# One shared unit ahead of the first expert and two behind the last in a mixture-of-experts kernel

**Trace summary.** One profiled execution on the slowest core, in us unless ns is written; L12 is line 12 of the kernel. 1 busy time (PEld: TensorE's weight loads), 2 busy tenths in 40 slices (PEclk: granted clock), 3 DMA queues, 4 the chain that ended last, 5 costly groups with the idle time before them and its releaser, 6 DMA issues. The chain is left out here.

```text
span 1501.9 us, 21397 instructions; the slowest of 8 cores (1474.2 to 1501.9 us)
## 1 busy us (share of the span) xinstructions
PE 1390.2 (93%) x7324; PEld 641.8 (43%) x7324; DVE 604.1 (40%) x1205; ACT 288.6 (19%) x423; POOL 230.1 (15%) x238
## 2 busy tenths in 40 slices
PE   4999999998998999999999999999999999977793
PEld 2443344543334444444444444444444444433331
DVE  5520057875444244244235353422243222522456
ACT  4642201130101111211210111112211222010122
POOL 5510011352000010010010101000100001163436
PEclk9999999999999999999999999999999999997897
DMA  6999894548400283194184838411570224999833
GB/s 204 305 345 344 240 198 149 184 137 209 94 14 18 75 174 85 64 172 81 63 181 86 178 75 155 105 61 66 130 157 29 77 68 112 199 221 243 223 113 140
DMA packets 62095, 216.76 MB, mean 144 GB/s; under 512 B 6208, under 2 KB 6208, under 8 KB 54464
## 3 DMA queue, kind: packets, MB, share of 16 engines
q0 software_dynamic: 17824, 100.92, 34.2%
q1 hardware_dynamic: 44192, 114.79, 22.7%
HBM read 203.61 MB, written 87.70 MB: 194 GB/s over the span
## 5 line engine op out<-in xcount | busy, mean ns | idle before, releaser
L317 PE MATMUL ob<-sall,SG 128*128 128x512 bf16 x1024 | 236.7, 385 | 19.5 <-DVE acc L825 7.9
L825 DVE TENSOR_TENSOR acc<-acc,ob 128x512 f32<-128x512 f32 x288 | 187.5, 687 | 10.3 <-PE ob L317 9.7
L317 PEld LDWEIGHTS ob<-sall,SG 128*128 128x128 bf16 x1024 | 98.4, 99 | 151.5 <-issue 43.7
L268 POOL DMA_DIRECT2D eall<-we x48 | 25.6, 559 | 849.4 <-PE h1pb L317 838.1
L317 PE MATMUL h1pb<-n2fm,sall 128*128 128x512 bf16 x512 | 124.3, 387 | 28.1 <-DMA sall<-ws 19.4
L317 PE MATMUL ob<-eall,GT 128*128 128x512 bf16 x592 | 133.8, 379 | 0.0
L787 DVE TENSOR_TENSOR SG<-sg,h2pb 128x512 bf16<-128x512 f32 x64 | 44.0, 688 | 217.9 <-PE h2pb L317 207.6
L317 PE MATMUL avp<-n1tm,pt 128*128 128x512 bf16 x512 | 121.7, 383 | 3.2 <-DVE x2t L567 3.2
L317 PE MATMUL stp<-n1fm,afm 128*128 128x512 bf16 x512 | 123.4, 384 | 0.0
L317 PE MATMUL h2pb<-n2fm,sall 128*128 128x512 bf16 x512 | 123.0, 384 | 0.0
L317 PE MATMUL h1pa<-n2fm,sall 128*128 128x512 bf16 x512 | 120.9, 379 | 0.6 <-DVE SG L787 0.6
(11 more groups left out here) (125 smaller groups left out, 1395.9 us busy)
## 6 DMA issues: line engine op xcount, KB each, us to landing
eall<-we POOLq DMA_DIRECT2D x48, 1024.0 KB, 20.8
xs<-zrow SPq DMA_DIRECT2D x10, 3380.0 KB, 31.0
ys<-ysb SPq DMA_DIRECT2D x37, 512.0 KB, 2.7
xr<-x SPq DMA_DIRECT2D x32, 512.0 KB, 5.5
sall<-ws POOLq DMA_DIRECT2D x10, 1536.0 KB, 37.8
xst<-xs SPq DMA_DIRECT2D x39, 260.0 KB, 2.8
ys<-zrow SPq DMA_DIRECT2D x16, 512.0 KB, 13.2
x2s<-x2t SPq DMA_DIRECT2D x16, 512.0 KB, 2.9
```

The source lines that it names most:

```text
L268: E(eng, lambda e, o=out_ap, i=in_ap, ss=s: e.dma_start(out=o, in_=i).then_inc(ss, 16))
L317: return lambda e: e.matmul(out, lhsT, rhs, start=start, stop=stop, skip_group_check=True)
L825: bank_free[k] = put("vector", lambda e, a=a, k=k: e.tensor_add(a, a, ob[k][:]), "dve")
```

**Starting point.**

| | us |
|---|---|
| Time, median of 3 runs | 1503.94 (1502.02 to 1506.3) |
| The profiled execution: its time | 1503.78 |
| The profiled execution: span of its slowest core, 7 | 1501.9 |
| Spans of cores 0 to 3 | 1482.7, 1478.1, 1474.2, 1477.0 |
| Spans of cores 4 to 6 | 1480.8, 1494.6, 1484.2 |
| TensorE busy, core 7 | 1390.2 (93% of the span) |
| VectorE / ScalarE / GpSimd busy, core 7 | 604.1 / 288.6 / 230.1 |

**Computes.**

```python
def _layernorm(x, axis=-1, eps=1e-5):
    m = jnp.mean(x, axis=axis, keepdims=True)
    v = jnp.var(x, axis=axis, keepdims=True)
    return (x - m) / jnp.sqrt(v + eps)
...
    def _L0_attn_ref(x, w_lhs, w_rhs):
        lhs = x * w_lhs
        rhs = x * w_rhs
        scores = jnp.einsum('nsd,ntd->nst', lhs, rhs)
        attn = jax.nn.softmax(scores, axis=2)
        return jnp.einsum('nst,ntd->nsd', attn, x)

    def _L0_ffn_ref(x, w12, w3, shared_w1, shared_w2, shared_w3, router_w, expert_bias):
        ...
        shared = jax.nn.silu(xf @ shared_w1.T) * (xf @ shared_w2.T) @ shared_w3.T
        scores = jax.nn.sigmoid(xf @ router_w.T)
        _, top_idx = jax.lax.top_k(scores + expert_bias, TOP_K)
        mask = jax.nn.one_hot(top_idx, N_EXPERTS, dtype=xf.dtype).sum(axis=-2)
        gates = scores * mask
        h12 = jnp.einsum('td,ehd->teh', xf, w12)
        h1, h2 = jnp.split(h12, 2, axis=-1)
        h = jax.nn.silu(h1) * h2 * gates[:, :, None]
        routed = jnp.einsum('teh,edh->td', h, w3)
        return (shared + routed).reshape(b, s, d)
...
    x = x + _layernorm(_L0_attn_ref(_layernorm(x, axis=-1), L0_attn_w_lhs, L0_attn_w_rhs), axis=-1)
    x = x + _layernorm(_L0_ffn_ref(_layernorm(x, axis=-1), ...), axis=-1)
```

**Modification.** Unit 0 alone now runs ahead of expert 0, then unit 1, expert 1, and so on to unit 7, expert 7, unit 8, unit 9. The lower rows are gathered during unit 7, the upper rows during unit 8, each behind unit 8's addition to its tile, and unit 9 waits for them. Piece 9 goes to slot 1 behind unit 7, piece 10 to a third slot at 104 KB. The normalized tiles that are scattered lie in what becomes slot 1, so that both halves of expert 0's weights are loaded at once and piece 1 waits for the scatters. All four PSUM output banks are in use from the fifth step of unit 0 on. The saved x2 rows are loaded into five buffers rather than eight, without waiting for the gathers, and the very last addition moves from GpSimd to VectorE.

```diff
-UNITS = [[(u, u % 2)] for u in range(9)] + [[(9, 1), (10, 0)]]
-NPRE = 2
+UNITS = [[(u, u % 2)] for u in range(9)] + [[(9, 1), (10, 2)]]
...
-    n2_off = [184 * KB, 184 * KB + 2 * DG, 204 * KB] + [100 * KB + 2 * DG * b for b in range(7)]
-    n2_buf = [0, 1, 2, 3, 4, 5, 6, 7, 8, 9, 0, 1, 3, 4, 5, 6]
+    n2_off = [50 * KB + 2 * DG * b for b in range(8)] + [184 * KB, 184 * KB + 2 * DG]
     n2tm = [sb_at(f"n2tm{b}", [P, DG], BF16, o) for b, o in enumerate(n2_off)]
-
-
-    s_off = [32 * KB, 50 * KB]
+    NB2 = len(n2tm)
+
+
+    s_off = [32 * KB, 50 * KB, 104 * KB]
...
-    NX2 = 8
+    NX2 = 5
     x2r = [sb_at(f"x2r{b}", [P, D], F32, (68 + 4 * b) * KB) for b in range(NX2)]
-    osb = [sb_at(f"osb{b}", [P, D], F32, (100 + 4 * b) * KB) for b in range(4)]
+    osb = [sb_at(f"osb{b}", [P, D], F32, (88 + 4 * b) * KB) for b in range(4)]
...
-        buf = n2_buf[g]
-        if g == 3:
-            wt("scalar", av_tok[3])
+        buf = g % NB2
...
     load_s_piece(0)
-    load_s_piece(1)
...
     load_e_half(0, 0)
+    load_e_half(0, 1)
...
-                if u == NSU - 1:
+                if u == NEXP:
+                    wt("vector", ya_tok[ti])
+                if u == NEXP + 1:
                     wt("vector", yk_tok[ti])
...
-    def e0_load():
+    def s1_load():
         for b in buf_free:
             wt("gpsimd", buf_free[b])
-        load_e_half(0, 1)
-
-    def next_s_load():
-
-        wt("gpsimd", state["slot"])
-        load_s_piece(UNITS[NPRE][0][0])
+        load_s_piece(1)
+
+    def all_banks():
+        banks[:] = [0, 1, 2, 3]
 
     hooks += [then((n2_turn, (NT - 2,)), (route_b, (2,)), (scatter, (8,))),
               then((n2_turn, (NT - 1,)), (scatter, (9,))),
               then((r_last, ()), (scatter, (10,))),
               then((ranks, (3,)), (scatter, (11,))),
-              then((route_b, (3,)), (r_blocks, ()), (scatter, (12,))),
-              then((r_out, ()), (scatter, (13,))),
-              then((scatter, (14,)), (scatter, (15,)), (blocks_begin, ()), (e0_load, ()))]
-    hooks += [then() for _ in range(6)] + [next_s_load]
+              then((route_b, (3,)), (r_blocks, ()), (scatter, (12,)), (all_banks, ())),
+              then((scatter, (13,)), (scatter, (14,)), (scatter, (15,)), (blocks_begin, ()), (s1_load, ())),
+              r_out]
...
-        wt("gpsimd", add_tok[(NSU - 2, i)])
+        wt("gpsimd", add_tok[(NEXP - 1, i)])
...
-        wt("gpsimd", ya_tok[i])
+        wt("gpsimd", add_tok[(NEXP, i)])
...
-            wt("sync", yk_tok[i])
...
-        wt("gpsimd", t)
-        wt("gpsimd", state[("x2", i)])
-        state[("add", i)] = put("gpsimd", lambda e: e.tensor_tensor(
-            osb[b][:], osb[b][:], x2r[i % NX2][:], ALU.add), "pool")
+        eng, sem = ("vector", "dve") if i == NT - 1 else ("gpsimd", "pool")
+        wt(eng, t)
+        wt(eng, state[("x2", i)])
+        state[("add", i)] = put(eng, lambda e: e.tensor_tensor(
+            osb[b][:], osb[b][:], x2r[i % NX2][:], ALU.add), sem)
...
-                k = u - NPRE if j == 0 and tb == 0 and u >= NPRE else None
-                before_e0 = u == NPRE - 1 and tb == 3 and j == nt - 1
+                k = u - 1 if j == 0 and tb == 0 and 1 <= u <= NEXP else None
+                before_e0 = u == 0 and tb == 3 and j == nt - 1
                 if before_e0:
 
                     wt("tensor", bank_free[BX])
@@ -1212,38 +1209,40 @@
                     load_e_half(k, 0)
                     load_e_half(k, 1)
 
-                    load_s_piece(UNITS[u + 1][0][0])
+                    load_s_piece(u + 1)
                 if j == min(1, tb) and pending is not None:
                     pending()
                     pending = None
-                    if u == NSU - 2 and tb == 1:
+                    if u == NEXP - 1 and tb == 1:
 
                         wt("scalar", ("dec", "cr_ys", 16))
                         credit("scalar", "cr_ys", 16)
                         state["ys"] = put("scalar", lambda e: e.activation(one1[:], one1[:], ACT.Copy), "act")
-                    if u == NSU - 2 and tb > 0:
+                    if u == NEXP - 1 and tb > 0:
                         for i in range(4 * tb - 4, 4 * tb):
                             gather_lower(i)
-                if u == NSU - 1 and tb == 0 and j == 1:
-                    for i in range(NT):
+                    if u == NEXP and tb > 0:
+                        for i in range(4 * tb - 4, 4 * tb):
+                            gather_upper(i)
+                if u == NEXP and tb == 0 and j == 1:
+                    wt("gpsimd", e_done[NEXP - 1])
+                    load_s_piece(10)
+            def pend(u=u, tb=tb, b=b, tok=tok):
+                t = p2(u, tb, b, tok)
+                if tb == 3 and u == NEXP - 1:
+                    wt("gpsimd", t)
+                    load_s_piece(9)
+                    for i in range(12, 16):
+                        gather_lower(i)
+                if tb == 3 and u == NEXP:
+                    for i in range(12, 16):
                         gather_upper(i)
                     for i in range(NX2):
                         x2_load(i)
-            def pend(u=u, tb=tb, b=b, tok=tok):
-                t = p2(u, tb, b, tok)
-                if tb == 3 and u < NPRE - 1:
-                    state["slot"] = t
-                if tb == 3 and u == NSU - 2:
-                    for i in range(12, 16):
-                        gather_lower(i)
-                    wt("gpsimd", t)
-                    load_s_piece(UNITS[-1][1][0])
             pending = pend
             nblk[0] += 1
-        if u == NPRE - 1:
-            banks[:] = [0, 1, 2, 3]
-        if u >= NPRE - 1 and u < NSU - 1:
-            expert(u - NPRE + 1, pending)
+        if u < NEXP:
+            expert(u, pending)
```

More of the change, by code:

```diff
@@ L94, in build_program @@
     x2t = [sb_at(f"x2t{b}", [P, D], F32, (176 + 4 * b) * KB) for b in range(2)]
-    n2_off = [184 * KB, 184 * KB + 2 * DG, 204 * KB] + [100 * KB + 2 * DG * b for b in range(7)]
-    n2_buf = [0, 1, 2, 3, 4, 5, 6, 7, 8, 9, 0, 1, 3, 4, 5, 6]
+    n2_off = [50 * KB + 2 * DG * b for b in range(8)] + [184 * KB, 184 * KB + 2 * DG]
     n2tm = [sb_at(f"n2tm{b}", [P, DG], BF16, o) for b, o in enumerate(n2_off)]
-    s_off = [32 * KB, 50 * KB]
+    NB2 = len(n2tm)
+    s_off = [32 * KB, 50 * KB, 104 * KB]
     e_off = [68 * KB, 92 * KB]
[L103 to L106, removed]
+    s_all = {(sl, n): sb_at(f"sall_{sl}_{n}", [P, n * 3, KB], BF16, s_off[sl])
+             for unit in UNITS for p, sl in unit for n in [S_PIECES[p]]}
+    s_w12 = {k: v[:, 0:2 * k[1], :].rearrange("p (n k) (c q) -> p n k c q", k=2, q=P) for k, v in s_all.items()}
+    s_w3 = {k: v[:, 2 * k[1]:3 * k[1], :] for k, v in s_all.items()}
     e_all = [sb_at(f"eall_{h}", [P, 12, KB], BF16, e_off[h]) for h in range(2)]
@@ L150, in build_program @@
     ve1, r1, nm1 = (sb_seq(n, [P, NT], F32) for n in ("ve1", "r1", "nm1"))
-    assert pp <= 204 * KB and 204 * KB + 2 * DG <= SG_end
+    assert pp <= SG_end
     pp = SG_end
@@ L237, in build_program @@
     names = ("s_c s_w s_cg s_z x20 x21 "
-             "pe act dve pool ws0 ws1 we0 we1 "
+             "pe act dve pool ws0 ws1 ws2 we0 we1 "
              "ya0 ya1 ya2 ya3 yk0 yk1 yk2 yk3 xr0 xr1 xr2 xr3 xr4 xr5 xr6 xr7 os0 os1 os2 os3 "
@@ L325, in load_s_piece @@
         n, sl = S_PIECES[p], slot_of[p]
-        dma("gpsimd", s_all[sl][n - 2][:, 0:2 * n, :],
+        dma("gpsimd", s_all[sl, n][:, 0:2 * n, :],
             ws_d[p][:, 0:n * 2 * KB].rearrange("p (a b) -> p a b", b=KB), S[f"ws{sl}"])
-        dma("gpsimd", s_all[sl][n - 2][:, 2 * n:3 * n, :],
+        dma("gpsimd", s_all[sl, n][:, 2 * n:3 * n, :],
             ws_d[p][:, n * 2 * KB:n * 3 * KB].rearrange("p (a b) -> p a b", b=KB), S[f"ws{sl}"])
@@ L597, in n2t @@
         for c in range(NCD):
-            f = lambda e, c=c: e.transpose(tp2[:, c, :], n2tm[n2_buf[g]][:, c * P:(c + 1) * P], idnb[:])
+            f = lambda e, c=c: e.transpose(tp2[:, c, :], n2tm[g % NB2][:, c * P:(c + 1) * P], idnb[:])
             if c == NCD - 1:
@@ L650, in route_a @@
             E("vector", lambda e, i=i, s=s: e.tensor_mul(
-                n2tm[n2_buf[NR * q + i]][:, D:DG].bitcast(F32), M[:, s], sc[:, s]))
+                n2tm[(NR * q + i) % NB2][:, D:DG].bitcast(F32), M[:, s], sc[:, s]))
         for k in range(2):
@@ L683, in scatter @@
     def scatter(i):
-        b = n2_buf[i]
+        b = i % NB2
         wt("gpsimd", idx_tok[i // NR])
@@ L763, in p1 @@
         q = slice(tb * 512, (tb + 1) * 512)
-        w = s_w12[sl][n - 2]
+        w = s_w12[sl, n]
         toks = []
@@ L808, in p2 @@
                 for j, (piece, sl, jl) in enumerate(tiles):
-                    w = s_w3[sl][S_PIECES[piece] - 2]
+                    w = s_w3[sl, S_PIECES[piece]]
                     f = mm(ob[k][:], SG[b][j][:, tt * P:(tt + 1) * P], w[:, jl, h * 512:(h + 1) * 512],
```

**After the run.** The edit saved 1.2% of the run time.

The changed kernel took 1486.16 us (median; 1483.99 to 1487.79), against 1504.32 us (1502.02 to 1506.3) before: a ratio of 0.9879, 95% interval 0.9855 to 0.9902. Two of its five executions, 1529.44 and 1667.61 us, are left out, because in them one die ran at a lower granted clock. It is faster by 1.2%, where 2.1% was forecast, and 1.2 us above the range. The profiled execution has a span of 1486.2 us, and its slowest core is 5, as forecast; before it was 7.

The account below looks back on a forecast made before the run. TensorE was taken to bound the kernel's end, stalling in the last shared unit. Core 5, then slowest, drops 20 us from 1494.6 to about 1475, less 3 us ahead of expert 0: 1472 by span, 1473 measured, range 1461 to 1485 us.

Parts of the forecast that it names:

- The end, core 7: Last shared unit on core 7: 19.4 us weight wait, 8.7 us activation wait, some 6 us of clock, together 34 us.
- the clock: TensorE's granted clock falling with its stalls near the end: some 6 us on core 7, 5 us on core 5.
- The end, core 5: TensorE stalls late on core 5: 12.5 us idle in one slice, some 3 beside it, 5 of clock, together 20 us.
- The reason given for the second wait: Last shared unit, core 7: 8.7 us wait for an activation behind an accumulation that waits for an upper row.
- The front: Ahead of expert 0: both weight halves load first, scatters land near 380 us, rows needed near 388; 3 us of gain.
- the need: When TensorE needs the first rows of expert 0: forecast near 388 us, holding narrowly.

**Why the prediction was too hopeful.**

**The outcome in one sum.** The kernel is 1.2% faster because the end of the kernel lost its stalls (15.9 us on core 5, 34.7 on core 7, the slowest core before), and not 2.1% faster because a new stall stands ahead of expert 0: TensorE waits 16.4 us there on core 5, now the slowest, and 12.3 to 20.1 us on the eight cores, for the first rows of the expert. By stretches, with the 62.1 us of the shared unit that moved from the second to the last taken out, core 5 went from 1494.6 to 1486.2 us: 5.8 gained in attention, 13.1 lost up to the end of expert 0, 15.9 gained behind expert 6.

**The end, core 7: right.** The prediction added the 19.4 us wait for the last piece's weights, an 8.7 us wait and the clock, 34 us together. The stretch behind expert 6 gained 34.7 us, and neither wait is in the trace after. The piece now has its own place, and its load is no longer behind the gathers.

**The end, core 5: right in kind, a little too large.** Forecast were 20 us, the stretch gave 15.9. The wait of 15.2 us went, but the wait for expert 7's rows grew from 6.1 to 9.0 us; the read waited for took 12.1 us beside piece 9 and the last lower gathers, where two reads of that stage had taken 8.3 and 9.3 before. TensorE's idle time in the stretch fell by 12.4 us. Its busy time for the same work fell by 3.5, with the granted clock of the stretch up from 0.92 to 0.96, where 5 were counted for the clock.

**The reason given for the second wait: wrong.** The prediction had TensorE wait for an addition that waited for an upper row. The trace before shows VectorE waiting 15.8 us on core 5 for GpSimd's inverse root of the variance, while the additions ahead of it had not waited for rows. On core 7, whose 8.7 us the prediction had read so, VectorE waited 0.5 us for an upper row and 9.3 for the root. On core 5 that instruction stood behind the last of 16 gathers (issued at 1396.81, the root at 1397.80). It was the order of GpSimd's program and not the data. Both readings gave the same forecast here, because the change ends the gathers before the final statistics begin. An arrangement that kept the gathers late but made the rows come sooner would have shown the difference.

**The front: this is the step that failed.** The prediction took 3 us of gain there, with both halves of expert 0's weights loaded first, the scatters landing near 380 us and the rows needed near 388, and called it narrow. The scatters landed at 377.4 on core 5, close to the estimate. Between that landing and the need lie the issue of the read and the read itself, and the sum had no term for either. What was wrong:

- The issue: from the scatters' landing to the read it is 4.4 us on SyncE. The trace before has them too (362.72 to 367.14 on core 5).
- The read: it took 13.3 us. Piece 1's load had been issued at 377.4, 4.4 us ahead of it; in the same trace the read took 2.5 to 2.7 us in a stretch with a low DMA share. These 17.7 us alone are more than the 8 us that the prediction had left.
- The need came at 378.9 us and not at 388. Attention had ended 5.8 us earlier, and the transposes of the first rows stand ahead of the last hidden tile of unit 0, not behind it, which is about 3.4 us more.

377.4 + 4.4 + 13.3 is 395.1, and TensorE gets on at 395.28. The clock was at 0.50 by then, and the next eight matmuls took 3.10 us where eight others took 1.89. The second stretch lost 13.1 us on core 5, which is less than the 16.4 us wait, because other waits there fell (those for additions from 10.1 to 3.1 us; how much of that the four PSUM banks gave, and how much went with the unit that moved away, is not shown), but 3 were to be gained: 16 of the error, against which 5.8 us in attention had not been foreseen. That makes about 10 us at the front and 4 at the end, which is the 14 us between the 1472 forecast for core 5's span and 1486.2.

**What put the scatters at 377.4.** From the first weights' issue to the scatters' landing it was 35.5 us before (327.21 to 362.72, core 5) and 56.0 after (321.42 to 377.40), with one more half of the weights ahead of the same last scatters. The first scatter behind the loads shows the same: it landed 23.5 us behind the first weights' issue before (issued at 329.19, 21.5 us to landing) and 43.6 after (324.98, 40.0 us). I take the extra 20.5 us as the price of loading both halves first; they free TensorE from nothing, since the second half is not needed until after the first. With one half ahead the scatters would land between 356.9 (35.5 us behind the first weights) and 360.7 (11.5 us behind the last scatter's issue, as before), and the read between about 375 and 378; this is an estimate from these rows, by which the 16.4 us would be nearly gone. That was not run, so the share of the two faults (the half ahead of the scatters, the piece ahead of the read) stays open; only their sum is shown.

The Trainium skill, in "DMA: Bandwidth & Descriptors", section "Two DMAs through the same engine are not ordered", says that within one queue of one DMA engine descriptors start in order; the landings of the kernel before on core 5 fit that: three loads issued from 327.21 on took a median of 16.7 us, and a scatter issued behind them at 329.19 landed 21.5 us later, where scatters issued before any of these loads took a median of 2.9. The same page of the Trainium skill, section "Issuing engines are not separate DMA queues", says that transfers of different issuers share 16 DMA engines and interleave; the trace agrees here too, as SyncE's 260 KB read took 13.3 us beside GpSimd's load and 2.7 where the DMA share was low.

**The gain in attention.** It came from cores 0, 3, 5 and 7 alone (4.4 to 6.9 us), whose attention had ended at 325.0 to 327.3 us before; the other four ended at 320.6 to 321.9 in both kernels. VectorE's waits on core 5, 190 to 270 us, in the kernel before:

```profile
DVE x2t L567 <- DMA x2s<-x2t: 9.7, 2, 7.5
```

It waited for a store of x2 to leave its buffer; these stores took a median of 14.1 us there (184 to 235 us), beside the loads of two pieces. The changed kernel loads one piece there, and the wait is absent. But the wait stood on all eight cores before (150 to 300 us: 6.0 to 9.7 us in total, 8.1 to 9.7 on the four that gained and 6.0 to 6.9 on the four that did not) and is absent on all eight after. So it explains the gain only if the other four could absorb theirs, and that is not shown: the cause of the 5.8 us stays open. Nor was it tried whether the piece left out or the new buffers of the scattered tiles removed the wait.

**What to carry to other kernels.**

When work moves ahead of a consumer, add up the whole chain to the first byte that it needs: everything queued ahead on the same DMA queue, the issue behind the landing, and the read at the speed that it has beside the load issued just before it. A bulk load that nobody needs yet is the first suspect when it goes out right ahead of a small transfer that someone waits for: such a read took 10.8 to 13.3 us here on eight cores. Letting the small one go first is the thing to try; it was not measured here. And where a wait ends at an engine that also issues transfers, look at what it had to issue first, before you blame the data.

**What the hardware showed that was not expected.**

One and the same 260 KB read landed in 2.5 to 2.7 us with the DMA engines nearly idle and in 8.3 to 13.3 us with their share near 1, a factor of three to five, although it was on another queue than the loads. An inverse root of one number per row, 0.55 us of GpSimd's time, stood behind 16 gathers in its program and held VectorE for 9.3 to 15.8 us on all eight cores. And four of eight cores that run the same program on like data ended attention 3 to 7 us later than the rest in the kernel before, and none did in the changed one.
